# The reset gate's input projection summed in PSUM by selection matmuls, with the VectorE add before the sigmoid removed

## The diff under test

The input projections of r and z are made together, row by row, in one bank of 512 columns (`ps_gi`) and copied to `gi_rz` in two ScalarE copies per chunk. In each step `input_rz` puts both gates' input parts into their banks: eight more matmuls (four column groups, each recorded as two), ahead of those for z, with the same identity columns as weights. The r matmuls of the state then add to that bank. The add `r_arg` on VectorE is gone, and ScalarE's sigmoid reads the transposed tile itself. The projection of a chunk has 12 parts where it had 10; the two new ones stand in steps 23 and 25.

```diff
-        gi_z = sb("gi_z", [P, D])
-        gi_r = sb("gi_r", [P, HALVES, STEPS, B])
+        gi_rz = sb("gi_rz", [P, 2 * D])
...
-            def copy_gi_z(q):
+            def copy_gi(q):
                 act.wait_ge(gi_summed, q + 1)
                 if runs_after(q, 1):
                     act.wait_ge(gi_used, q)
-                nc.scalar.activation(gi_z[:, :], ps_gi[:, 0:D], ACT.Copy).then_inc(gi_z_ready, 1)
-
-            def place_gi_r(q):
-                for half in range(HALVES):
-                    nc.scalar.activation(
-                        gi_r[:, half, :, :],
-                        ps_gi[:, D + half * P:D + (half + 1) * P].rearrange("p (s b) -> p s b", b=B),
-                        ACT.Identity, bias=r_bias[:, half:half + 1]).then_inc(gi_r_ready, 1)
+                for gate in range(GI_COPIES):
+                    nc.scalar.activation(gi_rz[:, D * gate:D * (gate + 1)], ps_gi[:, D * gate:D * (gate + 1)],
+                                         ACT.Copy).then_inc(gi_ready, 1)
...
             def gru_step(c, s):
                 n = STEPS * c + s
-                act.wait_ge(r_arg_ready, n + 1)
-                nc.scalar.activation(slot(cand_mul[:, :], 4, 2), r_arg[:, :, :], ACT.Sigmoid).then_inc(cand_parts, 1)
+                act.wait_ge(r_turned, n + 1)
+                nc.scalar.activation(slot(cand_mul[:, :], 4, 2), halves_of(turned_r[:, :])[:, :, 0:B], ACT.Sigmoid)\
+                  .then_inc(cand_parts, 1)
...
             def turn_rh(c, n, s):
                 dve.wait_ge(r_summed, n + 1)
                 nc.vector.transpose(turned_r[:, :], ps_r[:, 0:BLOCK]).then_inc(r_turned, 1)
-                dve.wait_ge(r_turned, n + 1)
-                if s == 0:
-                    dve.wait_ge(gi_r_ready, HALVES * (c + 1))
-                nc.vector.tensor_tensor(r_arg[:, :, :], halves_of(turned_r[:, :])[:, :, 0:B], gi_r[:, :, s, :],
-                                        ALU.add)\
-                  .then_inc(r_arg_ready, 1)
                 dve.wait_ge(hn_summed, n + 1)
...
-            def input_z(q, s):
+            def input_rz(q, s):
                 n = STEPS * q + s
                 if s == 0:
-                    pe.wait_ge(gi_z_ready, q + 1)
-
-                if runs_after(n, 1):
-                    pe.wait_ge(z_rows_ready, n)
-                for quad in range(QUADS):
-                    last = nc.tensor.matmul(gate_out(ps_z, quad), ident[:, B * s:B * s + B],
-                                            gate_cols(gi_z, None, 0, quad), start=True, stop=False,
-                                            skip_group_check=True)
+                    pe.wait_ge(gi_ready, GI_COPIES * (q + 1))
+
+                for gate, ps, emptied in ((0, ps_r, r_turned), (1, ps_z, z_rows_ready)):
+                    if runs_after(n, 1):
+                        pe.wait_ge(emptied, n)
+                    for quad in range(QUADS):
+                        last = nc.tensor.matmul(gate_out(ps, quad), ident[:, B * s:B * s + B],
+                                                gate_cols(gi_rz, None, gate, quad), start=True, stop=False,
+                                                skip_group_check=True)
...
             def gru_step(c, s):
-                                                    start=(gate != 1 and k == 0), stop=(k == HALVES - 1),
+                                                    start=(gate == 2 and k == 0), stop=(k == HALVES - 1),
...
-            RZ_AT = (1, 2, 4, 5, 7, 11, 13, 14, 16, 17)
+            RZ_AT = (1, 2, 4, 5, 7, 11, 13, 14, 16, 17, 23, 25)
...
-            LONE_WARM_UPS = {7: 6, 18: 7}
+            LONE_WARM_UPS = {7: 5, 18: 6}
...
+            def keep_warm_narrow(tiled):
+                for i in range(8):
+                    for quad in range(QUADS if tiled else 1):
+                        cols = slice(QF * quad, QF * (quad + 1)) if tiled else slice(0, P)
+                        nc.tensor.matmul(ps_gu[cols, B * i:B * (i + 1)], ident[:, cols], ones[:, 0, 0:B],
+                                         start=(i == 0), stop=True, skip_group_check=True)
```

More of the change, by code:

```diff
@@ L65, in build @@
         z_bias = sb("z_bias", [1, D])
-        r_bias = sb("r_bias", [P, HALVES])
+        r_bias = sb("r_bias", [P, HALVES, P])
         small = sb("small", [P, HALVES, B + 5])
@@ L80, in build @@
         turned_r = sb("turned_r", [P, BLOCK])
-        r_arg = sb("r_arg", [P, HALVES, B])
         z_rows = sb("z_rows", [P, BLOCK])
@@ L148, in build @@
         r_turned = sem("r_turned")
-        r_arg_ready = sem("r_arg_ready")
         z_rows_ready = sem("z_rows_ready")
@@ L157, in build @@
         gi_summed = sem("gi_summed")
-        gi_z_ready = sem("gi_z_ready")
-        gi_r_ready = sem("gi_r_ready")
+        gi_ready = sem("gi_ready")
         in_summed = sem("in_summed")
@@ L195, in build @@
         CLEARS, BIASES, POOL_CONSTS = 10, 2 + HALVES, 5
+        GI_COPIES = 2
         CONV_OPS = HALVES * TAPS
@@ L383, in _ @@
             nc.scalar.activation(table_warm[:, :], b_in[:, 0:1], ACT.Sigmoid)
-            copy_gi_z(0)
-            place_gi_r(0)
+            copy_gi(0)
             place_in(0)
@@ L452, in run @@
                         if s == STEPS - 2:
-                            copy_gi_z(c + 1)
+                            copy_gi(c + 1)
                         if s == STEPS - 1:
-                            place_gi_r(c + 1)
                             place_in(c + 1)
@@ L470, in _ @@
               .then_inc(biases_ready, 1)
-            nc.vector.tensor_tensor(r_bias[:, :], b_ir, b_hr, ALU.add).then_inc(biases_ready, 1)
+            nc.vector.tensor_tensor(r_bias[:, :, :], b_ir[:, :, None].to_broadcast([P, HALVES, P]),
+                                    b_hr[:, :, None].to_broadcast([P, HALVES, P]), ALU.add)\
+              .then_inc(biases_ready, 1)
             dve.wait_ge(cleared, CLEARS)
@@ L694, in gru_step @@
                             last = nc.tensor.matmul(gate_out(ps, quad), hid_cols(s, k), gate_cols(w_hh, k, gate, quad),
-                                                    start=(gate != 1 and k == 0), stop=(k == HALVES - 1),
+                                                    start=(gate == 2 and k == 0), stop=(k == HALVES - 1),
                                                     skip_group_check=True)
                     last.then_inc(summed, 1)
-            COLS = D // P
-            PRE_PARTS = COLS + HALVES * COLS + HALVES * HALVES
+            COLS = 2 * D // P
+            PRE_PARTS = COLS + HALVES * COLS
             def pre_rz(q, j):
@@ L706, in pre_rz @@
                     if runs_after(q, 1):
-                        pe.wait_ge(gi_z_ready, q)
-                        pe.wait_ge(gi_r_ready, HALVES * q)
+                        pe.wait_ge(gi_ready, GI_COPIES * q)
                 if j == COLS:
@@ L711, in pre_rz @@
                 k, col = j // COLS - 1, j % COLS
[L712 to L719, removed]
-                else:
-                    half, k = divmod(j - COLS - HALVES * COLS, HALVES)
-                    last = nc.tensor.matmul(ps_gi[:, D + half * P:D + (half + 1) * P],
-                                            w_ih[:, k, half * P:(half + 1) * P], x_pre[:, k, :], start=False,
+                if k < 0 and col < HALVES:
+                    last = nc.tensor.matmul(ps_gi[:, P * col:P * (col + 1)], r_bias[:, col, :], ident[:, :],
+                                            start=(col == 0), stop=False, skip_group_check=True)
+                elif k < 0:
+                    last = nc.tensor.matmul(ps_gi[:, P * col:P * (col + 1)], ones[0:1, 0, :],
+                                            z_bias[0:1, P * col - D:P * (col + 1) - D], start=False, stop=False,
+                                            skip_group_check=True)
+                else:
+                    last = nc.tensor.matmul(ps_gi[:, P * col:P * (col + 1)], x_pre[:, k, :],
+                                            w_ih[:, k, P * col:P * (col + 1)], start=False,
                                             stop=(k == HALVES - 1), skip_group_check=True)
@@ L859, in run @@
                     elif gru and not pre and (s in RZ_AT or s in IN_AT):
-                        pe.wait_ge(gi_r_ready, HALVES * CHUNKS)
+                        pe.wait_ge(gi_ready, GI_COPIES * CHUNKS)
                         keep_warm(1, ps_gi)
@@ L865, in run @@
                             keep_warm()
+                        keep_warm_narrow(LONE_WARM_UPS[s] == 6)
                     if gru and s < STEPS - 1:
-                        input_z(c, s + 1)
+                        input_rz(c, s + 1)
                     elif pre:
-                        input_z(c + 1, 0)
+                        input_rz(c + 1, 0)
             pe.wait_ge(pool_const, POOL_CONSTS)
@@ L884, in _ @@
                 pre_in(0, j, None)
-            input_z(0, 0)
+            input_rz(0, 0)
             pe.wait_ge(loaded_gru, 16)
```

## The computation

```python
def cell(h, x):
    gi = x @ W_ih + b_ih
    gh = h @ W_hh + b_hh
    i_r, i_z, i_n = jnp.split(gi, 3, axis=-1)
    h_r, h_z, h_n = jnp.split(gh, 3, axis=-1)
    r = jax.nn.sigmoid(i_r + h_r)
    z = jax.nn.sigmoid(i_z + h_z)
    n = jnp.tanh(i_n + r * h_n)
    h_new = (1.0 - z) * n + z * h
    return (h_new, h_new)
xs = jnp.swapaxes(inputs, 0, 1)
_, hs = jax.lax.scan(cell, initial_state, xs)
...
x = x + _L0_ffn_ref(_L0_cond_ref(...), ...)
x = x + _L1_ffn_ref(_L1_cond_ref(x, cond_2048[:, None, :], L1_cond_b), ...)
```

## The kernel as it stood

| what | value |
|---|---|
| timed runs | 568.85, 564.02, 567.8 us; median 567.8 |
| span of the profiled execution | 569.8 us |
| its mean granted TensorE clock | 0.976 of full speed |
| TensorE matmul busy | 511.5 us, 90%, 15458 matmuls |
| VectorE busy | 405.8 us, 71%, 1954 instructions |
| ScalarE busy | 196.0 us, 34%, 994 instructions |
| GpSimd busy | 59.4 us, 10% |
| chain that ended last | VectorE 36%, TensorE 36%, ScalarE 16%, issue 10% |

### One profiled run, no edit

One profiled execution on the slowest core, in us unless ns is written; L12 is line 12 of the kernel. 1 busy time (PEld: TensorE's weight loads), 2 busy tenths in 40 slices (PEclk: granted clock), 3 DMA queues, 4 the chain that ended last, 5 costly groups with the idle time before them and its releaser, 6 DMA issues.

```text
span 569.8 us, 35802 instructions
## 1 busy us (share of the span) xinstructions
PE 511.5 (90%) x15458; PEld 367.5 (64%) x15458; DVE 405.8 (71%) x1954; ACT 196.0 (34%) x994; POOL 59.4 (10%) x272
## 2 busy tenths in 40 slices
PE   7799889988999989998799979999699998999897
PEld 5565566666667666765576646666467666676576
DVE  2466667776888778877578757787577877887765
ACT  2122233333433343433233333343333333333331
POOL 1010011011111111111111110111101111111100
PEclk9899999999999999999799998999999999999989
DMA  6500000000000000001000000000000000000000
GB/s 201 201 4 5 4 22 5 3 5 15 11 4 6 13 22 5 4 5 32 6 3 5 13 24 5 5 4 14 24 4 4 5 13 14 4 4 5 22 2 18
DMA packets 6260, 10.92 MB, mean 19 GB/s; under 512 B 1105, under 2 KB 5457, under 8 KB 5842
## 3 DMA queue, kind: packets, MB, share of 16 engines
q1 hardware_dynamic: 6098, 8.55, 4.5%
HBM read 7.50 MB, written 1.05 MB: 15 GB/s over the span
## 4 chain that ended last, share of the span: by engine, by line
DVE 36%; PE 36%; ACT 16%; issue 10%; DMA 1%; SPq 0%; DVEq 0%; POOLq 0%; POOL 0%
PE ps_r L694 17%; DVE turned_r L486 9%; DVE cand_out L503 8%; ACT hid L398 8%; ACT cand_mul L391 8%; DVE hid L517 7%; DVE r_arg L490 6%; PE ps_moe L792 3%; PE ps_z L694 3%; PE ps_hn L694 2%; PE ps_z L680 2%; PE ps_gu L769 2%; DVE hidden L545 2%; DVE act_gate L534 2%; DMA w_hh<-in_w_hh 1%
## 5 line engine op out<-in xcount | busy, mean ns | idle before, releaser
L391 ACT ACTIVATE cand_mul<-r_arg 128x8 f32<-128x8 f32 x256 | 55.5, 217 | 284.7 <-DVE r_arg L490 284.7
L694 PE MATMUL ps_r<-w_hh,hid 128*4 128x64 f32 x4096 | 106.7, 222 | 47.4 <-DVE hid L517 30.4
L486 DVE STREAM_TRANSPOSE turned_r<-ps_r 128x64 f32<-128x64 f32 x256 | 63.5, 248 | 91.6 <-PE ps_r L694 89.1
L694 PEld LDWEIGHTS ps_r<-w_hh,hid 128*4 128x4 f32 x4096 | 59.2, 88 | 92.6 <-DVE hid L517 76.0
L694 PE MATMUL ps_z<-w_hh,hid 128*4 128x64 f32 x4096 | 107.5, 222 | 2.1 <-issue 2.1
L694 PE MATMUL ps_hn<-w_hh,hid 128*4 128x64 f32 x4096 | 106.5, 222 | 0.0
L340 POOL TENSOR_TENSOR hist<-hid,ones 128x8 f32<-128x8 f32 x256 | 53.0, 207 | 480.6 <-DVE hid L517 480.6
L680 PE MATMUL ps_z<-gi_z,ident 128*4 128x64 f32 x2048 | 76.2, 220 | 1.0 <-issue 1.0
L494 DVE STREAM_TRANSPOSE cand_in<-ps_hn 128x64 f32<-128x64 f32 x256 | 74.7, 292 | 0.3 <-PE ps_hn L694 0.3
L694 PEld LDWEIGHTS ps_z<-w_hh,hid 128*4 128x4 f32 x4096 | 72.3, 88 | 3.3 <-issue 3.2
L694 PEld LDWEIGHTS ps_hn<-w_hh,hid 128*4 128x4 f32 x4096 | 72.1, 88 | 0.3 <-issue 0.3
(11 more groups left out here) (119 smaller groups left out, 456.7 us busy)
## 6 DMA issues: line engine op xcount, KB each, us to landing
gate_up<-in_gu SPq DMA_DIRECT2D x1, 2048.0 KB, 8.8
x_pre<-in_x_c SPq DMA_DIRECT2D x8, 128.0 KB, 2.0
down<-in_dn SPq DMA_DIRECT2D x1, 1024.0 KB, 9.5
x_res<-in_x_c SPq DMA_DIRECT2D x8, 128.0 KB, 2.1
out_c<-out_sb SPq DMA_DIRECT2D x8, 128.0 KB, 1.7
w_hh<-in_w_hh SPq DMA_DIRECT2D x1, 768.0 KB, 6.8
w_ih<-in_w_ih SPq DMA_DIRECT2D x1, 512.0 KB, 4.5
w_ih<-in_w_ih SPq DMA_DIRECT2D x1, 256.0 KB, 4.4
```

What stands on the lines that cost most here:

```text
L391: nc.scalar.activation(slot(cand_mul[:, :], 4, 2), r_arg[:, :, :], ACT.Sigmoid).then_inc(cand_parts, 1)
L486: nc.vector.transpose(turned_r[:, :], ps_r[:, 0:BLOCK]).then_inc(r_turned, 1)
L694: last = nc.tensor.matmul(gate_out(ps, quad), hid_cols(s, k), gate_cols(w_hh, k, gate, quad), start=(gate != 1 and k == 0), stop=(k == HAL ...
```

## Timing with the edit

Change in run time: +2.8%.

The changed kernel takes 581.05 us (median of 4 runs, 579.33 to 583.09) against 568.33 us before (4 runs): 1.028 times the time before, with an interval of 1.024 to 1.033. It is slower, where a gain of 38 us had been forecast. The profiled execution's span is 580.3 us, its own time 582.01 us. Times and ratios here are of executions within 1.5% of the fastest of the same kernel; a single one lies outside and is left out (555.4 us, of the changed kernel as straight code).

A forecast was written before the change was run, and what follows sets the result against it. The serial GRU loop was held bound by the path from state through reset gate to next state, not TensorE; 256 x (14 x 0.11 + 18 x 0.18) / 32 = 38 us gained, less 1 to 2 us for copies and projection parts: 530 us, range 518 to 546.

The forecast's parts named there:

- removing the add: On the path from state through reset gate to next state: 0.20 us between add and sigmoid fall out, taken as 0.18 us a step.
- the eight matmuls' array time: In TensorE's idle time before the step: the eight selection matmuls hold the weight loads for 0.11 us.
- tight steps: Some 14 of 32 steps, with a projection part: TensorE has 0.22 us left, pays 0.11, so only 0.11 us is won.
- the others: The other 18 of 32 steps: TensorE has 0.36 us idle before the state, so the full 0.18 us is won.
- The step that failed: On TensorE before each step: new matmuls wait only for the early r transpose and stand in idle time, costing 0.11 us.
- The idle time before each state: TensorE's waits for the new state: 76.0 us in 226 steps, 0.34 us each, taken as room for the new matmuls.
- The forecast's way to slower: TensorE's order sets every step, its idle time unusable: 0.11 us more a step, 28 us, 596 us; slower by over 1% 0.03.

## Review

### Why the prediction was wrong

The main cause: TensorE ran out of program. The change adds 16 records to TensorE's program in each step (122 in the mean before, 138 after: eight matmul records and their eight weight loads). The program arrives in 16 KB pieces of 256 records, 127 pieces before and 144 after, and where TensorE stalls (chunk 4) it goes on 2.2 to 2.7 us after the transfer of a piece starts. The changed kernel comes to the end of a piece before the next is there, and stands still, often in the middle of the state's matmuls; from the last record before to the first one after, 0.5 to 1.4 us pass. The steps of chunks 1 to 7, outside the loop's jumps and the stretches at half clock, lose 37.7 us above the median step, nearly all by it, where they lost 3.0 us before.

- That removing the add shortens a step by 0.18 us: right. With the r selection matmuls left out as well (and with them the reset gate's input part), the kernel took 531.9 us and a step 1.805 us, where it was 1.983.
- That the eight matmuls' array time fits into TensorE's idle time: right as far as it goes. With the z selection matmuls issued twice in the kernel before, which adds the same records and leaves the add alone, the median step stayed at 1.983 us.
- That tight steps win 0.11 us and the others 0.18, 0.15 us in the mean: nearly right where nothing stalls. If each of a chunk's 32 steps is taken at its shortest in chunks 1 to 6, a chunk takes 63.5 us in the kernel before and 59.1 us in the changed one, both as straight code: 0.14 us a step, 35 us in eight chunks of the forecast's 38. (The median step fell by 0.111 us, to 1.872.) The gain was there, and the stalls took it back.
- The step that failed: "They wait only for the early r transpose, and stand in TensorE's idle time". The sum priced the matmuls by the 0.11 us that they hold the weight loads, as if TensorE could start whatever has its inputs, and put the supply of its program at nothing. The runs show that supply as the limit: 37.7 us. The idle time before each state, 0.34 us in the mean, was not all spare, because a piece that is used up later leaves the next one more time to arrive. At 122 records in 1.98 us a piece lasts 4.2 us; at 138 in 1.87 us it lasts 3.5 us.
- It takes both, more records and a shorter step. With the records added and the old step (the z selection issued twice in the kernel before) a piece lasts 3.7 us, and ordinary steps lost 8.5 us. With the short step and the old number of records (one selection left out) it lasts 3.8 us, and they lost 10.7 us without the r selection, 3.0 us without the z selection. With both they lost 37.7 us.
- The forecast's way to slower, TensorE's order adding 0.11 us to every step, had the right sign and not the mechanism. The added matmuls alone left the median step unchanged, and with a quarter of the columns in the r selection (which leaves out three quarters of the reset gate's input part) the kernel took 584.6 us, no less than with all.
- What shows that it is the program and not the work: with the z selection left out and the r selection kept, which makes the program as long as before, the kernel took 526.2 us, 55 us less than the changed kernel for eight matmul records a step. (This run leaves out the update gate's input part.) Their array time can't be the reason: the same number of records added to the kernel before left its median step at 1.983 us. And with the loop over chunks written out as straight code, work and order unchanged, the changed kernel took 547.5 us, 33 us less, about half of it from stalls in ordinary steps and half from the loop's jumps.
- Rows that could have warned were in the profile before: the instruction queue with 127 packets; over 15,000 matmul records in 570 us, many of only 64 columns; a chain with 10% "issue"; and three waits of 3.5 to 3.7 us for "issue" at the loop's jumps. A change that adds 14% to the longest program should have been held against them.

On this the Trainium skill, page "Runtime: NRT & Kernel Launch", section "Instruction fetch mechanics", says that an engine's program is refilled in 16 KiB blocks of 256 instructions while the current block runs, and that the cost is mostly hidden. The sizes agree with this trace (16 KB, 256 records); "mostly hidden" holds for the kernel before and not for the changed one, with its 37.7 us.

In chunks 1 to 7 the stretches at half clock lie at the loop's jumps: in the kernel before, TensorE's matmuls are idle for 3.5 us at a jump, from 270.1 to 273.6 us, and the granted clock is 0.50 from 272.5 to 279.3 us, the lower of its two levels (1.2 of 2.4 GHz). In the kernel with the z selection twice such stretches cost 12.0 us of excess in the profiled execution, 4.8 in the kernel before; as straight code neither kernel showed one before its end.

What stays open: why the transfer of the next piece starts so late. In chunk 4 of the changed kernel four transfers in a row start when 142, 121, 97 and 83 records are left, each 0.8 to 1.0 us into a step; two steps hold 276 records in the mean and a piece 256, so the lead shrinks piece by piece. Why straight code suffers less was not tried; its trace shows that the transfers start earlier there, with 119 records or more left, where in chunk 4 of the loop it is 83 to 186. Nor is it known why, with a program and a pace alike, the kernel without the r matmuls lost 10.7 us in ordinary steps and the one without the z matmuls 3.0.

### What to carry to other kernels

Count the instructions that a change adds to an engine's program beside their time, above all on an engine with thousands of small instructions: an fp32 matmul here is four records. If the profile's instruction queue moves a piece every 4 us, and the engine's idle time gives that piece time to arrive, filling that idle time with more instructions can cost more than their duration. An "issue" wait in the middle of a run of equal instructions, at equal distances in records, is the sign of it.

### What the runs showed of the hardware

A jump back of the loop left TensorE's weight loads idle for 3.3 to 4.0 us each time, with steps at half clock behind it that cost 0.8 to 6.1 us more (the most with the z selection issued twice); writing the loop out took the kernel before from 565.4 to 550.9 us. The stalls came in the changed kernel with 1.00 of the clock granted and with DMA nearly idle (a share of 0.04), so bandwidth was not short. A packet of 16 KB itself took 0.9 to 1.4 us, and TensorE went on 2.2 to 2.7 us after its start; how late the transfer starts and this delay together make the stall.
